# Moving the first group's routing scores into the attention before it

**Profile.** The page is one execution under the profiler, slowest core; times in us unless marked ns, Lnnn a source line. Parts: engine busy times, 40 slices in busy tenths (PEclk is TensorE's granted clock), DMA queues, the critical chain, the costliest instruction groups (busy, mean ns, idle before and its releaser), DMA issues. The chain is left out here.

```text
span 1152.4 us, 28621 instructions
## 1 busy us (share of the span) xinstructions
PE 909.0 (79%) x10913; PEld 717.3 (62%) x10913; DVE 732.9 (64%) x1798; ACT 579.9 (50%) x955; POOL 639.9 (56%) x656
## 2 busy tenths in 40 slices
PE   2478888874766576289996389899899899998998
PEld 1356766653322222089996278888888888886565
DVE  3566677544767585246553566777877778754765
ACT  1156778674776657246664133334434434433554
POOL 1248888672678777524443655546556465412454
PEclk9998899785987877679998589999999999999999
DMA  6222121105665944877765713241432404000010
GB/s 168 78 69 69 58 66 60 46 2 151 266 251 205 306 187 195 327 199 203 202 199 148 292 44 121 75 167 54 143 96 98 170 25 169 14 2 1 20 29 29
DMA packets 103654, 144.12 MB, mean 125 GB/s; under 512 B 13845, under 2 KB 84418, under 8 KB 97122
## 3 DMA queue, kind: packets, MB, share of 16 engines
q1 hardware_dynamic: 69698, 108.72, 28.0%
q0 software_dynamic: 8480, 20.99, 5.4%
q10 hardware_dynamic: 25344, 12.59, 3.6%
HBM read 76.60 MB, written 65.40 MB: 123 GB/s over the span
## 5 line engine op out<-in xcount | busy, mean ns | idle before, releaser
L1467 POOL DMA_INDIRECT rows_x<-rows_r,index_r x128 | 136.1, 1063 | 58.5 <-issue 37.7
L450 POOL TENSOR_TENSOR p_lo_a<-probs_a,p_hi_a 128x1024 f16<-128x1024 f32 x64 | 136.1, 2131 | 49.9 <-ACT p_hi_a L313 49.8
L913 POOL DMA_INDIRECT fetched_a<-rows_y,chosen_row x128 | 126.1, 986 | 61.9 <-DVE att_a L816 30.3
L626 PE MATMUL psum<-v_x_a,probs_a 128*128 128x65 f32 x1024 | 124.5, 275 | 0.0
L626 PEld LDWEIGHTS psum<-v_x_a,probs_a 128*128 128x128 f32 x1024 | 120.4, 193 | 0.0
L1671 POOL TENSOR_TENSOR h_lo_t<-hidden_t,h_hi_t 96x512 f16<-96x512 f32 x48 | 55.6, 1158 | 87.0 <-ACT h_hi_t L1621 87.0
L715 ACT ACTIVATE q_a_a<-psum 128x512 f16<-128x512 f32 x64 | 38.2, 597 | 128.2 <-PE psum L646 128.2
L312 ACT ACTIVATE probs_a<-psum 128x1024 f32<-128x1024 f32 x64 | 65.7, 1026 | 37.3 <-PE psum L170 37.2
L801 DVE TENSOR_REDUCE negmax_a<-psum 128x8 f32<-128x1024 f32 x64 | 78.3, 1224 | 9.3 <-PE psum L611 3.7
L359 DVE TENSOR_REDUCE negmax_a<-psum 128x8 f32<-128x1024 f32 x64 | 77.8, 1216 | 5.3 <-PE psum L186 5.1
L677 PE MATMUL psum<-wo,att_t_a 128*128 128x128 f32 x512 | 64.3, 279 | 17.4 <-DVE q_b_a L785 15.5
(11 more groups left out here) (368 smaller groups left out, 3158.4 us busy)
## 6 DMA issues: line engine op xcount, KB each, us to landing
values<-v_out_r SPq DMA_DIRECT2D x16, 1040.0 KB, 4.0
v_x_a<-values SPq DMA_DIRECT2D x16, 1040.0 KB, 7.8
keys<-k_out_r SPq DMA_DIRECT2D x16, 1024.0 KB, 4.0
listed_t<-rows_x SPq DMA_DIRECT2D x96, 128.0 KB, 2.4
rows_y<-result_t ACTq DMA_DIRECT2D x48, 256.0 KB, 2.3
k_a_a<-keys SPq DMA_DIRECT2D x16, 512.0 KB, 5.6
k_b_a<-keys SPq DMA_DIRECT2D x16, 512.0 KB, 7.3
q_pad_a<-narrow_q SPq DMA_DIRECT2D x64, 64.0 KB
```

The costliest lines, as they stand in the source:

```text
L450: nc.gpsimd.tensor_tensor(p_lo[:, s % RING0, :], probs[:, s % NPR, :], p_hi[:, s % RING0, :], ALU.subtract).then_inc(s_plo, 1)
L626: last_ = nc.tensor.matmul(PV[:, part, i * (HD + 1):(i + 1) * (HD + 1)], probs[:, s % 3, lane(part, i)], v_x[:, par, b % GB, h, :], start= ...
L913: nc.gpsimd.indirect_dma_start(fetched[:, b % NF1, k, :], None, rows_y, bass.IndirectOffsetOnAxis(ap=chosen["row"][:, b, k:k + 1], axis=0) ...
L1467: nc.gpsimd.indirect_dma_start(rows_x, bass.IndirectOffsetOnAxis(ap=index[:, g * GB + t, k:k + 1], axis=0), rows[:, g % 2, t, :, :].rearra ...
```

**Old kernel.**

| what | us |
|---|---|
| time, median of 3 runs (1147.46 to 1153.1) | 1147.8 |
| the profiled execution's own time | 1154.44 |
| its span | 1152.4 |
| start of the attention's last addition (line 382) | 271.64 |
| first instruction of routing | 272.22 |
| first scatter / start of the last one (line 1467) | 291.5 / 481.9 |
| scatters, 128 of them: busy, idle on issue, idle on the index | 136.1, 37.7, 20.9 |
| first transposed rows of the second half (line 1629) | 492.18 |

**Task.**

```python
x = x + _L0_xattn_ref(_layernorm(x), ctx, ctx, ...)       # 16 heads of 8
x = x + _L0_ffn_ref(_layernorm(x), gate_w, w1, w3, w2, e_bias)
x = x + _L1_xattn_ref(_layernorm(x), ctx, ctx, ...)       # 16 heads of 64
x = x + _L1_ffn_ref(_layernorm(x), ...)
...
def _L0_ffn_ref(hidden_states, gate_w, w1, w3, w2, e_bias):   # 32 experts, 4 per token
    scores = jax.nn.sigmoid(x @ gate_w.T)
    _, topk_ids = jax.lax.top_k(scores + e_bias[None, :], 4)
    topk_w = scores at topk_ids, divided by their sum
    combine = topk_w at topk_ids, 0 elsewhere
    out = sum over the 4 experts of (silu(x @ w1) * (x @ w3) * combine) @ w2
```

**Patch.**

`expert_head` allots the tiles and semaphores of the first group's head ahead of both stages. In `attention0`, slots 44 to 53 compute for group 0: the statistics (VectorE, slot 44), the reciprocal deviation (GpSimd, 45), the normalised rows (VectorE, 47), their upper halves and two constant tables (ScalarE, 48), the lower halves (VectorE, 49), eight transposes as a new fill (slot 50; its copy is shared by ScalarE and VectorE) and twelve logit matmuls as another (slot 53), whose sigmoid is an exponential on ScalarE, then +1 and a reciprocal on VectorE. The table and the expert bias are loaded by two DMAs at slot 40. In `experts0` group 0's head is gone: VectorE opens with the choice, TensorE with the ranks, ahead of the first `keep` pieces, and VectorE splits the weights of the second attention after the choice instead of before it; the full table is still loaded at the stage's start. The sigmoid of groups 1 to 7 stays the activation function.

```diff
+TURN0, LOGIT0 = 50, 53
+
+
 def fill_of(s):
+
+    if s in (TURN0, LOGIT0):
+        return 0, "t" if s == TURN0 else "l", 5 * G + (s == LOGIT0)
     g, at = divmod(s + FILL0, 8)
     if at < 5 and 0 <= g < G:
         return g, ORDER0[at], 5 * g + at
     return sum(1 for t in range(-FILL0, s) if fill_of(t))
-def attention0(nc, mem, psum, x_all, ctx_all, const, w, dram, ctx_rows):
+def expert_head(nc, mem):
+
+
+    def sb(name, shape, dt=F32):
+        return mem.enter_context(nc.sbuf_tensor(f"{name}_h0", shape, dt))
+
+    tiles = {"rows": sb("rows", [P, 2, GB, 2, D], F16), "score": sb("score", [P, 2, GB, E0]),
+             "ident16": sb("ident16", [P, P], F16), "half": sb("half", [P, 192], F16), "ebias": sb("ebias", [P, E0])}
+    names = ("stats", "mv", "rstd", "xhat", "hi", "lo", "score", "table")
+    return tiles, {n: mem.enter_context(nc.semaphore(f"{n}_h0")) for n in names}
+
+
+def attention0(nc, mem, psum, x_all, ctx_all, const, w, dram, ctx_rows, head, tables):
     NP = 2 * B
...
+
     narrow_q, narrow_k = dram
     T_BANK, M_BANK, PV, F_BANK = psum[:, 0:4, :], psum[:, 4:6, :], psum[:, 6, :], psum[:, 7, :]
     ATT_T, OUT = PV[:, 144:272], PV[:, 272:400]
+    F_HALF = F_BANK.bitcast(F16)
...
         @block.sync
         def _(sp):
+            def expert_tables():
+                sp.dma_start(raw_half[:, :], tables[0][:, 0:192]).then_inc(done["table"], 16)
+                sp.dma_start(tiles["ebias"][:, :], tables[1].partition_broadcast(P)).then_inc(done["table"], 16)
+
...
             for s in range(FIRST, LAST):
                 if s % 2 == 0 and 0 <= s + LM0 - 2 < NP:
                     maxima_row((s + LM0 - 2) // 2)
+                if s == TURN0 - 10:
+                    expert_tables()
                 g, at = divmod(s + FILL0, 8)
...
                     pe.wait_ge(s_xhat, g + 1)
                 if kind == "c" and g == 1:
                     pe.wait_ge(const["s_rest"], 32)
-                if kind in "xc":
+                if kind == "t":
+                    pe.wait_ge(done["lo"], 1)
+                    for t in range(GB):
+                        for h in range(2):
+                            last_ = nc.tensor.transpose(F_HALF[:, (2 * t + h) * P:(2 * t + h + 1) * P],
+                                                        tiles["rows"][:, 0, t, h, :], tiles["ident16"][:])
+                elif kind == "l":
+                    hi, lo = w["gate"]
+                    for t in range(GB):
+                        o = F_BANK[:, t * E0:(t + 1) * E0]
+                        nc.tensor.matmul(o, turned[:, t, 0, :], hi[:, :], start=True, stop=False)
+                        nc.tensor.matmul(o, turned[:, t, 0, :], lo[:, :], start=False, stop=False)
+                        last_ = nc.tensor.matmul(o, turned[:, t, 1, :], hi[:, :], start=False, stop=True)
+                elif kind in "xc":
                     for t in range(GB):
                         src = xhat[:, t, :] if kind == "x" else ctx_all[:, (g * GB + t) * D:(g * GB + t + 1) * D]
...
             def fill(s):
                 g, kind, n = fill_of(s)
                 act.wait_ge(s_fill, n + 1)
-                if kind in "xc":
+                if kind == "t":
+                    nc.scalar.activation(TURNED[:, 0:512], F_HALF[:, 0:512], ACT.Copy).then_inc(s_hi, 1)
+                elif kind == "l":
+                    nc.scalar.activation(expo[:, :, :], F_BANK[:, 0:GB * E0].rearrange("p (t e) -> p t e", e=E0), ACT.Exp,
+                                         scale=-1.0).then_inc(s_hi, 1)
+                elif kind in "xc":
                     nc.scalar.activation((x_hi if kind == "x" else c_hi)[:, :], F_BANK, ACT.Copy).then_inc(s_hi, 1)
                 elif kind in "qk":
...
                     nc.scalar.activation(p_hi[:, s % RING0, :], pair, ACT.Exp, scale=scale).then_inc(s_exp_hi, 1)
                 if fill_of(s):
                     fill(s)
+                if s == TURN0 - 2:
+                    act.wait_ge(done["table"], 32)
+                    nc.scalar.activation(tiles["half"][:, :], raw_half[:, :], ACT.Copy)
+                    nc.scalar.activation(tiles["ident16"][:, :], ident[:, :], ACT.Copy)
+                    act.wait_ge(done["xhat"], 1)
+                    nc.scalar.activation(tiles["rows"][:, 0, :, 0, :], xhat[:, :, :], ACT.Copy).then_inc(done["hi"], 1)
         @block.vector
...
             def lower(s):
                 g, kind, n = fill_of(s)
                 dve.wait_ge(s_hi, n + 1)
-                if kind in "xc":
+                if kind == "l":
+                    nc.vector.tensor_single_scalar(expo[:, :, :], expo[:, :, :], 1.0, ALU.add).then_inc(s_lo, 1)
+                    dve.wait_ge(s_lo, n + 1)
+                    nc.vector.reciprocal(tiles["score"][:, 0, :, :], expo[:, :, :]).then_inc(done["score"], 1)
+                    return
+                if kind == "t":
+                    last_ = nc.vector.tensor_copy(TURNED[:, 512:1024], F_HALF[:, 512:1024])
+                elif kind in "xc":
                     hi, lo = (x_hi, x_lo) if kind == "x" else (c_hi, c_lo)
                     last_ = nc.vector.tensor_tensor(lo[:, :], F_BANK, hi[:, :].bitcast(F32), ALU.subtract)
...
                     for n in range(GB):
                         statistics(1, n)
                     aggregate(1)
+                if s == TURN0 - 6:
+                    dve.wait_ge(s_xhat, G)
+                    dve.wait_ge(s_x, GB)
+                    for t in range(GB):
+                        last_ = nc.vector.bn_stats(stats[:, t, :], x_all[:, t * D:(t + 1) * D])
+                    last_.then_inc(done["stats"], 1)
+                    dve.wait_ge(done["stats"], 1)
+                    for t in range(GB):
+                        last_ = nc.vector.bn_aggr(meanvar[:, t, :], stats[:, t, :])
+                    last_.then_inc(done["mv"], 1)
+                if s == TURN0 - 3:
+                    dve.wait_ge(done["rstd"], 2)
+                    dve.wait_ge(s_fill, fills_to(G - 1, "x"))
+                    for t in range(GB):
+                        last_ = nc.vector.tensor_scalar(xhat[:, t, :], x_all[:, t * D:(t + 1) * D], meanvar[:, t, 0:1],
+                                                        rstd[:, t:t + 1], ALU.subtract, ALU.mult)
+                    last_.then_inc(done["xhat"], 1)
+                if s == TURN0 - 1:
+                    dve.wait_ge(done["hi"], 1)
+                    nc.vector.tensor_tensor(tiles["rows"][:, 0, :, 1, :], xhat[:, :, :], tiles["rows"][:, 0, :, 0, :],
+                                            ALU.subtract).then_inc(done["lo"], 1)
                 g, at = divmod(s + 27, 8)
                 if 2 <= g < G and at < GB:
...
                     deviation(1)
                     for n in range(GB):
                         normal(1, n)
+                if s == TURN0 - 5:
+                    pool.wait_ge(done["mv"], 1)
+                    pool.wait_ge(s_xhat, G)
+                    nc.gpsimd.tensor_tensor(vareps[:, :], meanvar[:, :, 1], const["eps"][:, :].broadcast_to([P, GB]),
+                                            ALU.add).then_inc(done["rstd"], 1)
+                    pool.wait_ge(done["rstd"], 1)
+                    nc.gpsimd.tensor_tensor(rstd[:, :], vareps[:, :], const["power"][:, :].broadcast_to([P, GB]),
+                                            ALU.pow).then_inc(done["rstd"], 1)
                 g, at = divmod(s + 22, 8)
                 if 2 <= g < G and at == 0:
...
     record = sb("record", [P, E0, REC], F16)
     W1_HI, W1_LO, W3_HI, W3_LO = (slice(n * I0, (n + 1) * I0) for n in range(4))
     W2_HI, W2_LO = (slice(4 * I0 + n * D, 4 * I0 + (n + 1) * D) for n in range(2))
-    ident16 = sb("ident16", [P, P], F16)
+    tiles, made_early = head
+    ident16, half, ebias, rows, score = (tiles[n] for n in ("ident16", "half", "ebias", "rows", "score"))
     slot, shift = sb("slot", [P, B, E0]), sb("shift", [P, E0])
     base_x, base_w = sb("base_x", [1, TILES], I32), sb("base_w", [1, TILES], I32)
     s_scatter, s_zero, s_padded, s_late = [sem("scatter0"), sem("scatter1")], sem("zero"), sem("padded"), sem("late")
...
         row_a, row_b = rt("row_a", [1, TILES]), rt("row_b", [1, TILES])
         pad_at = rt("pad_at", [P, 2], U32)
-        s_table, s_raw = rsem("table"), [rsem(f"raw{n}") for n in range(6)]
+        s_raw = [rsem(f"raw{n}") for n in range(6)]
         s_set = rsem("set")
-        s_stats, s_mv, s_rstd, s_xhat, s_hi, s_lo = (rsem(n) for n in ("stats", "mv", "rstd", "xhat", "hi", "lo"))
-        s_turn, s_turned, s_logit, s_score, s_mark, s_sum, s_rank, s_placed, s_index = (
-            rsem(n) for n in ("turn", "turned", "logit", "score", "mark", "sum", "rank", "placed", "index"))
+        s_stats, s_mv, s_rstd, s_xhat, s_hi, s_lo, s_score, s_table = (
+            made_early[n] for n in ("stats", "mv", "rstd", "xhat", "hi", "lo", "score", "table"))
+        s_turn, s_turned, s_logit, s_mark, s_sum, s_rank, s_placed, s_index = (
```

(63 more changed lines are left out.)

**Outcome.** New time over old: 1.0031, so close to no change.

The changed kernel took 1154.88 us, median of 42 runs (1148.39 to 1161.86), against 1151.7 us for the kernel before in as many runs (1147.41 to 1157.17). The ratio is 1.0031, interval 1.0021 to 1.0042: slower by 2.4 to 4.8 us. The profiled execution has a span of 1154.0 us (1152.4 before).

The account below looks back on a forecast made before the run. The prediction took routing to end with the keys-and-values pipeline on TensorE, ScalarE and VectorE, not the scatters. Routing's +0.5 us and the attention's +1.5 us gave +2 us: 1149.5 us, range 1144 to 1153.5.

Parts of the forecast that it names:

- sign: Whole kernel: slower, by +2 us; chances faster by over 0.5% 0.10, within 0.5% 0.82, slower 0.08.
- the 10 us of the first scatter: Opening of routing: first scatter 10 us earlier, almost none of it at the end, as later scatters wait for their index.
- The first scatter at 281.4: Opening of routing: the first scatter starts near 281.4 instead of 291.53, after a choice needing only the small table's load.
- Routing half a microsecond late: Routing: keys-and-values pipeline about 1.5 us late, less 1 us the scatters had to spare: +0.5 us.
- the 4.8: Opening of routing: the wait for the tables, which the prediction put in at 276.40.
- the prediction's rival: Routing: early scatters relax the keys-and-values pipeline's buffer waits by several us, about 1141 us; faster by over 0.5%: chance 0.10.
- The attention's 1.5 us: Attention: TensorE's twenty extra instructions and new waits cost +1.5 us; ScalarE's 2 us of copies mostly fit its idle time.
- The range: Whole kernel: forecast time between 1144 and 1153.5 us, around 1149.5.
- a sum of +2 us: Whole kernel: +0.5 us in routing and +1.5 us in the attention, given as 1149.5 us.

**Why the prediction was right in sign and wrong in size.**

**The main cause.** The change makes the kernel 0.31% slower (0.21% to 0.42%) because the first group's head (the work up to its routing scores), placed in the attention, makes VectorE late in a loop where it has little slack. The attention takes one sequence per pair of slots, 5.38 us at full clock. Four VectorE pieces (normalised rows, lower halves, the sigmoid's +1 and reciprocal) lengthen three pairs to 6.33, 6.05 and 7.44 us in the changed kernel's second trace, 3.7 us in all: 2.8 us because the division of the attention's output stands behind these pieces on VectorE, and 0.9 us because TensorE's granted clock falls to 0.51 at the end of the third. With these four alone left out the same pairs took 5.55, 5.37 and 5.38 us and the kernel 1146.4 us against 1147.1 before the change (ratio 1.0006, 0.9986 to 1.0026). With the head computed in the attention but not used, the kernel was 0.62% slower (0.40% to 0.84%). Routing, for which it was done, gives back 1 to 2 us by the traces, less than they differ among themselves, and nothing that the timing can show (ratio 1.0005, 0.9982 to 1.0029, with the attention freed of the head).

**Where the 10 us of the first scatter went: right.** The prediction said that routing's earlier opening would be lost because each later choice stands in the pipeline of keys and values. The index of group 0 came 11.3 us sooner after the attention, and the last scatter only 3.9 us sooner in one trace of the changed kernel and 1.7 in the other. With the next group's statistics moved ahead of the choice the first scatter started 6.4 us earlier still; group 1's scatters then waited 9.08 us for their index and the end did not move.

**The first scatter at 281.4: wrong, without effect.** The prediction let the first scatter follow the first choice at once. It started at 289.8, although its index was written at 283.1. The step missed that GpSimd's program has group 1's reciprocal deviation ahead of it, which waits for statistics that VectorE now makes after the choice. An engine's program order had to be followed for one instruction more.

**Routing half a microsecond late: not what the traces show, and within what the timing leaves open.** The prediction put the lower half of the context 2.4 us late, because VectorE splits the weights after the choice. It took off 1.2 us for work out of the way, added 0.7 for the load of the sigmoid's function table on ScalarE, and went on with 1.5, although these terms make 1.9. Counted from the attention's end the lower half came 0.8 us late, and group 1's index 0.6 us early. The routing table was in 3.3 us after the last addition and not the 4.8 that had been read from a load behind it. The choice no longer stands between that lower half and group 1's work on VectorE, nor the first ranks on TensorE. Later groups gain where ScalarE waits for a row buffer that the scatters still read; these two waits shrank from 1.77 and 2.96 us to 1.24 and 1.80 (1.36 and 2.14 in the second trace). So the prediction's rival, an early start that relaxes these waits, is at work, but little of the several us that it promised reached the end. Here is the longer wait in the changed kernel, ScalarE's timeline:

```profile
389.23 0.63 ACT L1322 ACTIVATE rows_h<-xhat_r 128x512 f16<-128x512 f32 x1 [1.80 <-DMA rows_x<-rows_h,index_r]
```

**The attention's 1.5 us: the step that failed.** The prediction read ScalarE's idle time of 1.41 us per pair, let ScalarE's new copies fit into it, and gave +1.5 us to TensorE's twenty extra instructions and the new waits. With those instructions in place and VectorE's four pieces out, three pairs of slots took 16.30 us against 16.14 for three ordinary ones: 0.2 us. VectorE had no term in the sum. Its four pieces make 3.5 us in those three pairs. VectorE idles only 0.8 to 1.2 us at a time there at full clock, and in the attention the normalised rows last 1.97 us and the lower halves 1.69, where routing has them at 1.08 and 0.68, because GpSimd's 2.13 us passes run beside them. The Trainium skill, SBUF — State Buffer, in "SBUF: two separate sides", says that VectorE and GpSimd share one pair of ports as an exclusive lock held for a whole instruction, which VectorE needs in its 2-port modes and, against a GpSimd instruction that reads SBUF, with two SBUF inputs. The trace agrees for three of the four pieces, which end 0.85, 0.56 and 0.08 us after GpSimd's pass. The fourth, the reciprocal, starts only after the pass has ended, so no run shows what it does beside one.

**The range: missed for two reasons.** Of the 5.4 us between the forecast 1149.5 and the measured 1154.9, 3.9 are the level of the kernel before: 1147.8 us was the median of three runs, 1151.7 that of 42, whose times spread over 10 us. The forecast named a sum of +2 us, and 1149.5 is +1.7 over 1147.8; the measured difference is 3.6 (2.4 to 4.8). That the sign came out right owes nothing to the mechanism given for the attention.

**What stays open.** Without its use the head costs 4.6 to 9.6 us by the timing, more than the 3.7 us above. Part of the rest is seen over the five pairs from the normalised rows on (to the additions of the 23rd to the 27th sequence). Against 5.38 us each they lose 6.2, 4.6, 6.9 and 4.5 us in the four traces with all four pieces, 2.9 us with the normalised rows and lower halves only, 0.2 and 0.0 us in the two kernels without any, and 1.8 in the kernel before. In the pair with the +1 and the reciprocal the granted clock was 0.70, 0.86, 0.79 and 0.76 in the four traces that have them there and 1.00 in the other four; the pair behind it lost 1.2, 0.9, 1.8 and 0.0 us in the first four and nothing in the others. So the clock falls with these pieces and adds to their price, but one trace of each kernel does not show what makes it fall, and it falls elsewhere too: the kernel before had two pairs of 7.89 us at 0.59 and 7.14 at 0.50, and a pair at 0.50 costs 1.8 us more than one at 1.00.

**What to carry to other kernels.**

Before work is moved into the slack of an earlier stage, take the slack of the very engine that gets it, at the place in its program where it will stand, and look at what waits behind it. A VectorE instruction from SBUF to SBUF beside a GpSimd pass is priced with the pass, not by its time elsewhere; a source in PSUM was free of this (VectorE's half of the transposed copy took 0.42 us and ended while GpSimd's pass still ran). What has a wait to hide in, as the sigmoid's last two steps had at the next stage's opening, belongs there.

**What the runs showed of the hardware.**

- The lock works both ways. In the kernel before, a scatter's descriptors that started 0.07 us behind a 3.35 us VectorE subtraction of two SBUF tiles took 4.11 us instead of 0.96 (VectorE's and GpSimd's timelines). The same happened at the other two places where a scatter met such a subtraction of 3.35 and 4.41 us: 4.15 and 4.21 us.

```profile
347.47 3.35 DVE L1384 TENSOR_TENSOR record_x<-raw_even_r,record_x 128x3072 f16<-128x3072 f32 x1
```

```profile
347.54 4.11 POOL L1467 DMA_INDIRECT rows_x<-rows_r,index_r  x1 [0.30 <-issue]
```

- VectorE's reciprocal of 128x128 single-precision numbers takes 0.95 us, over three times an addition of that shape (0.28 us).
- TensorE's clock in one stretch of the attention differed between executions of one program: 0.84, 0.65, 1.00, 0.70 over four successive pairs in one trace of the changed kernel and 1.00, 1.00, 1.00, 0.86 over the same pairs in the other, which took 26.5 and 25.2 us. Over the whole stretch from the 20th sequence to the last the two traces differ by 2.2 us.
